# Rough round of a blocked recurrence: the rows of bank 3 added by TensorE instead of copied to PSUM by VectorE

**Trace summary.** One profiled execution on the slowest core, in us unless ns is written; L12 is line 12 of the kernel. 1 busy time (PEld: TensorE's weight loads), 2 busy tenths in 40 slices (PEclk: granted clock), 3 DMA queues, 4 the chain that ended last, 5 costly groups with the idle time before them and its releaser, 6 DMA issues. The chain is left out here.

```text
span 2939.3 us, 47976 instructions
## 1 busy us (share of the span) xinstructions
PE 2612.4 (89%) x10918; PEld 1905.0 (65%) x10919; DVE 2164.4 (74%) x5780; ACT 1559.7 (53%) x3989; POOL 1010.6 (34%) x1017
## 2 busy tenths in 40 slices
PE   8978888888888988787888999999999999989997
PEld 7856666666666766666666666666666655555554
DVE  7746766777676776676767488777777888878887
ACT  5634444444444444444444366566665577767775
POOL 0245555665565655555554200000000000003333
PEclk9989998999999998898989999999999999999999
DMA  8657776777777776776766777577777766569996
GB/s 255 175 161 206 217 213 199 221 217 214 206 217 216 216 216 193 209 218 200 209 205 180 193 197 192 151 238 238 239 235 242 219 172 175 169 168 252 252 253 170
DMA packets 194301, 611.14 MB, mean 208 GB/s; under 512 B 41855, under 2 KB 47999, under 8 KB 164489
## 3 DMA queue, kind: packets, MB, share of 16 engines
q1 hardware_dynamic: 120607, 370.34, 42.6%
q0 software_dynamic: 73632, 240.13, 29.7%
HBM read 468.71 MB, written 141.62 MB: 208 GB/s over the span
## 5 line engine op out<-in xcount | busy, mean ns | idle before, releaser
L860 POOL DMA_INDIRECT kept<-ln_table,kept x800 | 837.5, 1047 | 558.7 <-DVE shared L1092 310.1
L1617 PE MATMUL acc<-shared,state 128*125 128x512 f32 x2244 | 798.9, 429 | 15.2 <-ACT state L1487 13.3
L901 ACT ACTIVATE shared<-kept 128x512 fp32r<-128x512 f32 x800 | 439.4, 624 | 292.7 <-remote 236.5
L954 PE MATMUL agg<-shared,onehot 128*125 128x512 f32 x1200 | 401.5, 430 | 154.2 <-DVE shared L1092 138.1
L1617 PEld LDWEIGHTS acc<-shared,state 128*125 128x125 f32 x2244 | 412.5, 189 | 157.1 <-ACT acc L1539 28.8
L1444 POOL TENSOR_TENSOR out<-h,lx 125x512 f32<-125x512 f32 x50 | 64.5, 1289 | 1095.6 <-DVE h L1973 1095.6
L954 PEld LDWEIGHTS agg<-shared,onehot 128*125 128x125 f32 x1200 | 238.0, 202 | 236.9 <-DVE shared L1092 149.5
L1617 PE MATMUL acc<-W_low,state 128*125 128x512 f32 x800 | 315.1, 394 | 0.0
L1617 PE MATMUL acc<-last_high,state 128*125 128x512 f32 x748 | 304.0, 406 | 0.0
L975 PE MATMUL gps<-Wx_high,zT_high 128*125 128x512 f32 x800 | 235.0, 417 | 68.7 <-ACT zT_high L936 68.7
L1092 DVE TENSOR_TENSOR low_part<-kept,shared 128x512 fp32r<-128x512 f32 x400 | 266.2, 695 | 8.7 <-issue 1.7
(11 more groups left out here) (247 smaller groups left out, 4497.1 us busy)
## 6 DMA issues: line engine op xcount, KB each, us to landing
xg<-total_rows SPq DMA_DIRECT2D x100, 896.0 KB
xg<-gate_rows SPq DMA_DIRECT2D x88, 896.0 KB
gate_rows<-gout SPq DMA_DIRECT2D x200, 224.0 KB
total_rows<-total SPq DMA_DIRECT2D x50, 896.0 KB
kept<-ln_table,kept POOLq DMA_INDIRECT x800
lx<-x_rows POOLq DMA_DIRECT2D x50, 250.0 KB, 7.4
out_dram<-out POOLq DMA_DIRECT2D x49, 250.0 KB, 2.8
held<-in_x_dram SPq DMA_DIRECT2D x25, 448.0 KB
```

Source lines behind the costliest of these rows:

```text
L860: e.indirect_dma_start(out=rows[j % RING][:, :], out_offset=None, in_=table[:, :], in_offset=bass.IndirectOffsetOnAxis(ap=ends[:, b, j, 0: ...
L901: e.activation(high[j % PARTS][:, :], rows[j % RING][:, :], ACT.Copy).then_inc(s_high, 1)
L954: m = e.matmul(sums[0:L, :], onehot[:, j % HOT_RING, :], part[j % PARTS][:, :], start=(j == 0 and part is high), stop=(part is low_part), ...
L1617: m = e.matmul(acc[n][0:L, :], stationary[:, k, :], weights[k][:, n * PAIR:(n + 1) * PAIR], start=begins, stop=(k == K - 1), skip_group_ch ...
```

**Timings so far.**

| | us |
|---|---|
| median of three runs | 2943.36 (2936.43 to 2949.65) |
| the profiled execution | 2940.89, span 2939.3 |
| rough round's loop, stretch read | 1672 to 1868 |
| TensorE busy in it | 196.00 of 196.00, granted clock 0.99 |
| VectorE / ScalarE busy in it | 173.93 / 121.19 |
| VectorE's copy to bank 3 in it | 37 times, 688 ns each, 25.5 in all |
| identity products for banks 0 to 2 in it | 108, 421 ns each |
| TensorE's product queue in it | weight loads waited 24.0 us for h and 15.8 us for state from VectorE |

**Reference program.**

```python
def step(carry, x_t):
    h_prev, c_prev = carry
    combined = jnp.concatenate((x_t, h_prev), axis=1)
    f_t = jax.nn.sigmoid(combined @ W_f + b_f)
    i_t = jax.nn.sigmoid(combined @ W_i + b_i)
    c_tilde = jnp.tanh(combined @ W_c + b_c)
    c_t = f_t * c_prev + i_t * c_tilde
    o_t = jax.nn.sigmoid(combined @ W_o + b_o)
    h_t = o_t * jnp.tanh(c_t)
    return ((h_t, c_t), h_t)
...
x = x + _L0_gnn_ref(_layernorm(x, axis=-1), edge_index, L0_gnn_W1, L0_gnn_b1, L0_gnn_W2, L0_gnn_b2)
x = x + _L0_ffn_ref(_layernorm(x, axis=-1)[None], ...)[0]
```

**Modification.** In the rough round TensorE adds the rows of bank 3 with a fourth identity product, placed between the last product of bank 2 and the first of bank 3; VectorE's copy is left out there. Rounds change and final still seed bank 3 from VectorE, and the count that they wait for loses the rough round's share.

```diff
                     def seeded(n):
                         if first:
                             return
-                        if kind == "rough":
-                            e.wait_ge(s_seed_v, SEEDED + (s - SKIP))
-                        elif n == 3:
-                            e.wait_ge(s_seed_v, SEEDED + (STEPS - 1 - SKIP) + (r - CHANGE) * (STEPS - 1) + s)
+                        if n == 3:
+                            e.wait_ge(s_seed_v, SEEDED + (r - CHANGE) * (STEPS - 1) + s)
                         else:
                             e.wait_ge(s_seed, SEEDED + (r - CHANGE) * (2 * (STEPS - 1)) + (s - 1) * 2 + (n + 1))
...
                         for k in range(1, K):
                             product(2, k)
-                        seeded(3)
+                        if kind == "rough":
+                            add_rows(3)
+                        else:
+                            seeded(3)
                         m = product(3, 0)
...
                         if kind == "rough":
                             decayed()
-                        if not last:
+                        if not last and kind != "rough":
                             seed()
                         if kind == "rough" and not first and not last:
                             weights_low()
```

**Predicted.** The prediction took TensorE's order of products as the rough round's chain: no gain from the hidden copy, 37 x 0.23 = 8.5 us for the added product, say 8, on 2943.4 us, giving 2951 us, range 2944 to 2958.

**After the run.** The kernel needs nearly the same time, 0.25% more.

The changed kernel took 2948.89 us in the median of 42 runs, the kernel before 2941.49 us in 42 runs beside it: ratio 1.0025, 95% interval 1.0019 to 1.0031, that is 7.4 us (5.6 to 9.1 us) slower.

The account below looks back on a forecast made before the run.

Parts of the forecast that it names:

- The copy on VectorE: Rough round: removing VectorE's copy, 0.69 us per step, gains nothing; VectorE would wait about 0.6 us for ScalarE's first sigmoid.
- its issue spacing: Rough round, TensorE ahead of bank 3's four products: one added identity product of 512 columns costs 0.20 to 0.25 us per step.
- The run of twelve products: TensorE's rough step: twelve products in a row take 2.96 us, 0.25 us each; ScalarE waits for them before each bank.
- the sum: Rough round: 37 steps times 0.23 us give 8.5 us, taken as 8 us, on top of 2943.4 us.
- the little that the prediction took off: Rough round: 8.5 us lowered to 8 us where ScalarE's or VectorE's order already held the gate back.
- The delay: Bank 3's later end passes through ScalarE's cell gate and VectorE's order to chunk 0's state, without slack: 0.20 to 0.25 us.
- A side remark: TensorE before turning the first h chunk: an idle gap of 0.28 us would hide the added product for the turn.
- The strongest way to a slower kernel: Later bank 3 pushes second-half gates behind next-step work, turns of chunks 2 and 3 queue: 0.45 us per step, 2960 us.

**Why the prediction was right, and where its reasoning was not.**

The main cause of the outcome: the added identity product stands in TensorE's unbroken row of products ahead of the completion of bank 3, and that completion starts the path that ends in the next step's first product: ScalarE's cell gate, VectorE's input times cell gate, VectorE's move of chunk 0 to state. A rough step grew from 5.36 to 5.60 us, one product's spacing of 0.23 us to within 0.01, in 37 steps 8.9 us, against a measured 7.4 us (5.6 to 9.1; ratio 1.0025, 1.0019 to 1.0031). With the same product moved behind that of bank 2, where TensorE waits for the state, the step was 5.40 us and the kernel took the time of the one before (ratio 1.0000, 0.9989 to 1.0011). The time was forecast at 2951 us, 0.27% more; it was 2948.89 us, 0.25% more.

Point by point:

- The copy on VectorE was said to be hidden, because VectorE's next dependent work starts when ScalarE's first sigmoid ends. This held, with nothing to spare: VectorE's own work behind the copy ended at 1771.33, the same moment as the sigmoid. With the copy kept and the product added as well, the step was 5.59 us and the kernel 1.0024 of before (1.0013 to 1.0035), the same as with the copy gone (5.60 us, 1.0025). In the changed kernel the freed time reappears as VectorE's wait for the sigmoid, 27.6 us in the stretch from 1672 to 1860 against 6.2 us before.
- The product was said to cost its issue spacing, 0.20 to 0.25 us. It cost 0.24 us per step, and two more of them at the same place 0.46 us. The Trainium skill, in "TensorE: Matmul & The Clock Gate", section "Back-to-back issue gap", gives N / 2.4 + 2.5 ns for a single product at the full clock, about 216 ns for 512 columns. This case's trace has 0.23 us from start to start at a granted clock of 1.00, 7% above that. The same section's sustained figure of some 131 ns for 512 columns isn't met here at all. The measured spacing is used in every sum.
- The run of twelve products was read as 0.25 us each (2.96 / 12), and as what ScalarE waits for before each bank. The first is a little high, because the last product's whole 0.39 us is in the 2.96: from start to start it is (2.96 - 0.39) / 11 = 0.23 us, which the sum used. The second is wrong: before the change ScalarE waited for TensorE ahead of its first sigmoid (56.9 us in 35 waits) but hardly ever for bank 3 (0.2 us, once). By its own order it came to bank 3's gate just as that bank was complete: its work ahead ran from 1767.02 for 0.50 us, the bank's last product ended at 1767.42, and the gate began at 1767.45. So a later bank meant waiting at once: a step grew by the whole spacing, and the little that the prediction took off (8.5 to 8 us) because an order might have held the gate back did not show. The time, 5.6 to 9.1 us slower, can't tell 8 us from the 8.9 us of the steps.
- The delay was said to pass from bank 3 over ScalarE's cell gate and VectorE's order to the state. This held. With bank 1's identity product put behind the turns, the turn of chunk 0 came 0.24 us earlier behind bank 3's last product (0.46 instead of 0.70 us), but the move to state stayed at 1.05 us, and the kernel at 1.0032 of before (1.0019 to 1.0044).
- A side remark was wrong: the idle gap of 0.28 us ahead of the turn of chunk 0 was taken for slack that would hide the product for the turn. In the changed kernel the gap is 0.28 us still, and the turn starts 0.53 us after VectorE began the h chunks (1768.58 to 1769.11), where it was 0.31 us before (1767.42 to 1767.73). With three identity products at bank 3 h was done by 1771.42 and the turn came at 1771.99, after a gap of 0.27 us that no engine ended. So the gap goes with TensorE's order here: the load of the turn's weights begins 0.23 us after the start of the product ahead of it, with one identity product there (0.23 us, with bank 1's put behind the turns) as with two (0.46 us from the start of the pair). The sum came out right because it followed the other path, and that one sets the state: a single turn takes 0.23 us, so chunk 0's is done by about 1769.35, 0.12 us before the move starts, and with the turn 0.24 us earlier the state didn't move.
- The strongest way to a slower kernel, 0.45 us per step through a queue behind the turns of chunks 2 and 3, did not come about. Even with two more products the step grew by 0.23 us for each.

The stretch had TensorE busy for 196.00 of 196.00 us before, and yet the product cost 0.04 us at one place and 0.24 us at another. The Trainium skill, in "Perfetto Trace Analysis", section "Identifying the Most-Contended Engine", says that the busy share of the matmuls is no good measure of TensorE's headroom. The trace agrees: the weight loads alone were busy 131.06 of 196.00 us, and there was room for one more product per step.

**What to carry to other kernels.**

Work moved to an engine costs what its place in that engine's order costs. Ask which completion stands behind the new instruction, and put it in a stretch where the engine waits anyway: here the same instruction cost 0.24 us per step (7.4 us in all) ahead of bank 3's products, and 0.04 us per step, too little for the time to show, where TensorE waited for the next state.

Work taken away gains only if its engine's next dependent work was waiting for it. Compare that work's start with the end of its other input: here they agreed to 0.03 us, and the time saved turned into a wait. Such agreement doesn't say that there is room left: here the engine's own work ended at that same moment.

**What the hardware showed that was not expected.**

The idle gap that the profile shows ahead of a turn's weight load (0.28 us, put down to VectorE's h) was not all a wait for h. It stayed at 0.27 to 0.28 us in the changed kernel and with three identity products at bank 3, where both chunks of h had been done for some 0.57 us; the load began 0.46 us after the start of the pair of products ahead of it, two issue spacings. The loads of the ordinary products begin 0.23 us ahead of their own product (1768.19 and 1768.42). The Trainium skill, in "TensorE: Matmul & The Clock Gate", section "Step-by-step: what each phase is for", says that TensorE can pull weight loads ahead of matmuls in flight; the loads of the ordinary products agree with it, those of the turns, which begin within 0.01 us of the turn itself (1769.11 and 1769.12), do not. A wait in the program ahead of an instruction isn't enough to explain it: the identity products stand behind waits too, and their loads begin early (the pair's at 1768.42, products at 1768.65). Whether it is the turn's 16-bit type or something else about it, no run here separates.
